# A fused linear-attention and gated-FFN layer: outputs turned by DMA, fp16 output projection, other banks and another order

**Profile.** How to read it: one execution, slowest core, us unless ns; L and a number is a source line. 1 busy time by engine, 2 the same in 40 slices (tenths; PEclk the granted TensorE clock), 3 DMA queues, 4 the chain that set the end, 5 groups by cost and what they waited for, 6 DMA issues and landing times.

```text
span 1189.5 us, 38226 instructions
## 1 busy us (share of the span) xinstructions
PE 1103.7 (93%) x15106; PEld 825.0 (69%) x15106; DVE 911.7 (77%) x2198; ACT 729.6 (61%) x1341; POOL 476.7 (40%) x493
## 2 busy tenths in 40 slices
PE   4799999999999999999999999999999999999996
PEld 3576767767677776767767677677767767677764
DVE  6777778787787877778777777777778787787774
ACT  3566666666666666666666666666666666666663
POOL 5433433433434433434433434433433433434342
PEclk9999999999999999999999999999999999999999
DMA  3011211112121121212112121121212112121121
GB/s 117 15 37 22 49 28 44 28 29 48 24 50 26 25 53 22 49 28 47 24 29 49 22 55 22 22 55 22 49 27 49 23 29 49 22 46 22 23 46 23
DMA packets 137392, 43.12 MB, mean 36 GB/s; under 512 B 110592, under 2 KB 136832, under 8 KB 137216
## 3 DMA queue, kind: packets, MB, share of 16 engines
q1 hardware_dynamic: 137216, 40.68, 15.7%
HBM read 11.08 MB, written 4.19 MB: 13 GB/s over the span
## 4 chain that ended last, share of the span: by engine, by line
PE 76%; DVE 18%; issue 3%; ACT 3%; POOL 0%; DMA 0%; POOLq 0%; ACTq 0%
PE b_s L510 8%; PE b_n L493 8%; PE b_n L477 6%; PE b_oT L542 6%; PE b_s L535 5%; PE b_x L432 5%; PE b_y L432 5%; PE b_x L434 5%; PE b_x L433 5%; DVE o L936 3%; PE b_s L528 3%; PE b_y L434 2%; PE b_y L433 2%; DVE k_lo L958 2%; PE b_q L432 2%
## 5 line engine op out<-in xcount | busy, mean ns | idle before, releaser
L364 POOL TENSOR_TENSOR w_lo<-weights,w_hi 128x512 f16<-128x512 f32 x256 | 297.6, 1163 | 594.5 <-ACT w_hi L746 594.5
L921 DVE SCALAR_TENSOR_TENSOR weights<-b_s,causal 128x512 f32<-128x512 f32 x256 | 176.0, 688 | 87.9 <-PE b_s L510 87.5
L746 ACT ACTIVATE w_hi<-weights 128x512 f16<-128x512 f32 x256 | 160.4, 627 | 131.9 <-DVE weights L921 131.6
L715 ACT ACTIVATE q_sq<-b_q 128x512 f32<-128x512 f32 x128 | 76.5, 598 | 175.9 <-PE b_q L434 175.9
L493 PE MATMUL b_n<-v_hi,k_tok 128*64 128x198 f16 (+2 forms) x1536 | 91.2, 224 | 34.1 <-DVE norm_sq L948 33.9
L936 DVE TENSOR_TENSOR o<-b_s,rden 128x256 f32<-128x256 f32 x256 | 108.7, 425 | 8.8
L953 DVE SCALAR_TENSOR_TENSOR q_lo<-b_q,norm_inv,q_hi 128x512 f16<-128x512 f32 x128 | 95.1, 743 | 18.5 <-ACT q_hi L727 18.5
L535 PE MATMUL b_s<-v_hi,w_hi 128*128 128x66 f16 x1024 | 107.2, 194 | 0.0
L535 PE MATMUL b_s<-v_lo,w_hi 128*128 128x66 f16 x1024 | 106.1, 193 | 0.0
L535 PE MATMUL b_s<-v_hi,w_lo 128*128 128x66 f16 x1024 | 105.4, 193 | 0.0
L493 PEld LDWEIGHTS b_n<-v_hi,k_tok 128*64 128x64 f16 x1536 | 72.7, 108 | 45.2 <-DVE norm_sq L948 44.8
(11 more groups left out here) (175 smaller groups left out, 3313.5 us busy)
## 6 DMA issues: line engine op xcount, KB each, us to landing
x_in<-X SPq DMA_DIRECT2D x16, 256.0 KB, 3.5
x_res<-X SPq DMA_DIRECT2D x16, 256.0 KB, 3.2
out<-out_sb SPq DMA_DIRECT2D x16, 256.0 KB, 2.6
k_tok<-k_hi SPq DMA_TRANSPOSE x128
k_tok<-k_lo SPq DMA_TRANSPOSE x128
vs_rows<-vs_hi SPq DMA_DIRECT2D x96, 1.0 KB
vs_rows<-vs_lo SPq DMA_DIRECT2D x96, 1.0 KB
wv<-WvT SPq DMA_DIRECT2D x1, 512.0 KB, 3.9
```

Source lines behind the costliest of these rows:

```text
L364: pool.tensor_tensor(w_lo[:, h], weights[:, h], w_hi[:, h], ALU.subtract).then_inc(w_lo_ready[h], 1)
L746: act.activation(w_hi[:, h], weights[:, h], ACT.Copy).then_inc(w_hi_ready[h], 1)
L921: dve.scalar_tensor_tensor(out=weights[:, h], in0=b_s[h][:, :].rearrange("p (c q) -> p c q", c=C), scalar=W_SCALE, in1=causal_all, op0=ALU ...
```

**Starting point.**

| | before |
|---|---|
| median of 3 runs | 1191.82 us (1191.37 to 1193.04) |
| profiled execution | 1191.2 us, span 1189.5 us |
| PE busy | 1103.7 us, 93% |
| PE weight loads | 825.0 us, 69% |
| DVE busy | 911.7 us, 77% |
| ACT busy | 729.6 us, 61% |
| POOL busy | 476.7 us, 40% |
| DMA queue q1, share of 16 engines | 15.7% |
| granted TensorE clock | 0.998 of full speed |

**Computes.**

```python
# X (16, 512, 128); Wq, Wk, Wv (1024, 128); Wo (128, 1024); 16 heads of 64
xn = _layernorm(x, axis=-1)
# attention on xn, per head:
qn = jnp.max(jnp.linalg.norm(q, axis=-1), axis=-1)[..., None, None]
kn = jnp.max(jnp.linalg.norm(k, axis=-1), axis=-1)[..., None, None]
q = LIM * q / qn
k = LIM * k / kn
kv = jnp.cumsum(k[..., :, None] * v[..., None, :], axis=2)
num = A0 * jnp.cumsum(v, axis=2) + A1 * jnp.einsum('bhnd,bhnde->bhne', q, kv)
ksum = jnp.cumsum(k, axis=2)
den = A0 * jnp.arange(1, n + 1, dtype=q.dtype) + A1 * jnp.einsum('bhnd,bhnd->bhn', q, ksum)
vh = num / den[..., None]
s = vh @ Wo.T + bo
# FFN on xn, hidden size 384, int weights / 127:
g = _silu((silu(xn @ wg.T) * (xn @ wu.T)) @ wd.T)
x = x + s * g
```

**Modification.**

- The normalised outputs `o` are split into fp16 parts while they are in SBUF (high part ScalarE, low part GpSimd, which was VectorE), and two transposing DMAs turn them. The transposes on TensorE and their bank are gone.
- The output projection takes fp16 operands. For that the rows of Wo are scaled once by powers of two (`scale_wo`, at the start), and the identity that turns the result (`up_diag`) takes the scale back.
- The states go to the bank `b_t` (the former `b_oT`), the FFN products from `b_x` to `b_n`.
- The sums of v stay where they are made: `vs` holds the high parts in rows 0 to 2 and the low parts in rows 32 to 34, and a matmul for each chunk and head picks them with `chunk_pick`. The 192 small DMAs to `vs_rows` are gone. `sum_values` has 64 stationary columns where it had 128.
- The order of the stretches on TensorE, ScalarE, VectorE and GpSimd is another one. The statistics of the layer norm are made some pairs earlier.

```diff
             def norms(n):
...
-                if some(n - 1):
-                    pe.wait_ge(state_hi_ready, n - 1)
-                    pe.wait_ge(state_lo_ready, n - 1)
+                if some(n):
+                    pe.wait_ge(norm_sq_ready, n)
...
+            def sums_before(u):
+                pe.wait_ge(weights_ready, 2 * u + 2)
+                for c in range(1, C):
+                    for h in range(2):
+                        pe.matmul(o_bank(h)[:, c], chunk_pick[:, c - 1], vs[:, (u // NP) % 2, 2 * (u % NP) + h],
+                                  start=(c == 1), stop=False, skip_group_check=True)
+
             def attend_before(u):
-                pe.wait_ge(weights_ready, 2 * u + 2)
-                for h in range(2):
-                    pe.matmul(b_s[h][:, VE:4 * VE], w_ones[:, :],
-                              vs_rows[:, 2 * (u % NP) + h].rearrange("p c e -> p (c e)"),
-                              start=True, stop=False, skip_group_check=True)
...
-            def turn_outputs(u):
-                pe.wait_ge(o_ready, 2 * (u + 1))
-                for c in range(C):
-                    mm = pe.transpose(b_oT[:, c * P:(c + 1) * P], o[:, c].rearrange("p h e -> p (h e)"), ident[:, :])
-                mm.then_inc(oT_ps, 1)
-
             def project_out(u, mixed_before):
                 t = u % NP
-                pe.wait_ge(oT_hi_ready, u + 1)
-                pe.wait_ge(oT_lo_ready, u + 1)
+                pe.wait_ge(oT_hi_in, 16 * (u + 1))
+                pe.wait_ge(oT_lo_in, 16 * (u + 1))
...
-                split_product(b_y[:, :], [w[:, t, :] for w in wo_p], (oT_hi[:, :], oT_lo[:, :]),
+                split_product(b_y[:, :], [w[:, t, :] for w in wo_p], (oT_hi[:, :, :], oT_lo[:, :, :]),
...
             def body(b, first, last):
                 for t in range(NP):
...
                     scores(u)
+                    if t in (1, 3, 5):
+                        pe.wait_ge(silu_h_ready, NF * b + (t + 1) // 2)
+                    if t in (2, 4, 6):
+                        pe.wait_ge(hidden_ready, NF * b + t // 2)
...
                     if more:
                         norms(n)
+
+                    if t < 5 or not last:
+                        pe.wait_ge(v_lo_ready, NP * b + 4 + t)
+                    if t < 4:
+                        values(b, 1, t)
...
+                    states(u, half, pair, NP * b + (4 if t < 4 else 8))
                     if more:
                         spread_norms(n)
+                    sums_before(u)
+
+                    if more:
                         pe.wait_ge(norm_sq_ready, n + 1)
-                    states(u, half, pair, NP * b + (4 if t < 4 else 8))
...
                     attend_before(u)
...
+                    if not (first and t == 0):
+                        project_out(u - 1, b)
                     for h in range(2):
                         attend_own(u, h, half, pair)
 
+                    if t == 1 and not first:
+                        turn_mixed(b - 1)
+                    if t == 2 and not last:
+                        sum_xn(b + 1)
+                    if t == 3 and not last:
+                        turn_xn(b + 1, b_t)
+                    if t in (5, 6) and not last:
+                        sum_values(b + 1, t - 5)
+
...
# ScalarE
-            def copy_oT(u):
-                act.wait_ge(oT_ps, u + 1)
-                if some(u):
-                    act.wait_ge(y_part, u)
-                act.activation(oT_hi[:, :], b_oT[:, :], ACT.Copy).then_inc(oT_hi_ready, 1)
+            def copy_outputs(u):
+                act.wait_ge(o_ready, 2 * (u + 1))
+                if some(u):
+                    act.wait_ge(oT_hi_in, 16 * u)
+                    act.wait_ge(o_lo_ready, u)
+                act.activation(o_hi[:, :, :, :], o[:, :, :, :], ACT.Copy).then_inc(o_hi_ready, 1)
...
                     more = not (last and t == NP - 1)
...
+                    if not (first and t == 0):
+                        copy_outputs(u - 1)
                     if more:
                         square_q(n)
                         square_k(n)
                     copy_weights(u, 0)
-                    if not (first and t == 0):
-                        copy_oT(u - 1)
...
# GpSimd, first in each pair; VectorE's outputs_lo is gone
+            def outputs_lo(u):
+                pool.wait_ge(o_hi_ready, u + 1)
+                if some(u):
+                    pool.wait_ge(oT_lo_in, 16 * u)
+                pool.tensor_tensor(o_lo[:, :, :, :], o[:, :, :, :], o_hi[:, :, :, :], ALU.subtract)\
+                    .then_inc(o_lo_ready, 1)
...
# SyncE, ahead of turn_keys in each pair; move_sums is gone
+            def turn_outputs(u):
+                if some(u):
+                    sp.wait_ge(y_part, u)
+                sp.wait_ge(o_hi_ready, u + 1)
+                sp.dma_start(oT_hi[:, :, :], o_hi[:, :, :, :].rearrange("p c h e -> p (c h e)"), transpose=True)\
+                    .then_inc(oT_hi_in, 16)
+                sp.wait_ge(o_lo_ready, u + 1)
+                sp.dma_start(oT_lo[:, :, :], o_lo[:, :, :, :].rearrange("p c h e -> p (c h e)"), transpose=True)\
+                    .then_inc(oT_lo_in, 16)
```

More of the change, by code:

```diff
@@ L19 @@
 V_LOG = 0
+O_LOG = 8
 Q_SCALE = 64.0
@@ L79, in build @@
         down_diag = sb("down_diag", [P, NP, P], F32R)
+        wo_sq = sb("wo_sq", [P, NP, D])
+        wo_t = sb("wo_t", [P, NP, D])
+        col_sq = sb("col_sq", [P, 1])
+        col_exp = sb("col_exp", [P, 1], I32)
+        col_biased = sb("col_biased", [P, 1], I32)
+        col_half = sb("col_half", [P, 1], I32)
+        col_exp_down = sb("col_exp_down", [P, 1], I32)
+        col_exp_up = sb("col_exp_up", [P, 1], I32)
+        col_down = sb("col_down", [P, 1], I32)
+        col_up = sb("col_up", [P, 1], I32)
+        col_diag = sb("col_diag", [P, P], F32R)
+        up_diag = sb("up_diag", [P, P])
+        bo_t = sb("bo_t", [P, 1])
         ident = sb("ident", [P, P])
@@ L139, in build @@
         o = sb("o", [P, C, 2, DH])
-        oT_hi = sb("oT_hi", [P, N], F32R)
-        oT_lo = sb("oT_lo", [P, N], F32R)
+        o_hi = sb("o_hi", [P, C, 2, DH], F16)
+        o_lo = sb("o_lo", [P, C, 2, DH], F16)
+        oT_hi = sb("oT_hi", [P, C, P], F16)
+        oT_lo = sb("oT_lo", [P, C, P], F16)
         b_s = [pb("b_s0"), pb("b_s1")]
@@ L174, in build @@
         wo_scaled = sem("wo_scaled")
+        wo_sq_ready = sem("wo_sq_ready")
+        col_sq_ps = sem("col_sq_ps")
+        col_step = sem("col_step")
+        col_diag_ready = sem("col_diag_ready")
+        col_ps = sem("col_ps")
+        wo_t_ready = sem("wo_t_ready")
+        out_scale_ready = sem("out_scale_ready")
         ffn_scaled = sem("ffn_scaled")
@@ L274, in store @@
                 sp.dma_start(out_dram[b], out_sb[:, :, :]).then_inc(out_stored, 16)
[L276 to L286, removed]
             def turn_keys(n):
@@ L388, in _ @@
                 pool.memset(before_chunk[:, c, c:3], 1.0).then_inc(pool_const, 1)
+                pool.memset(before_chunk[:, c, 32 + c:32 + 3], 1.0).then_inc(pool_const, 1)
             pool.memset(ones_r[:, :].bitcast(F32), 1.0).then_inc(pool_const, 1)
[L390 to L392 removed]
             pool.memset(v_hi[:, :, :, :, :], 1.0).then_inc(v_filled, 1)
             pool.memset(v_lo[:, :, :, :, :], 0.0).then_inc(v_filled, 1)
[L395 to L396 removed]
+            pool.memset(vs[:, :, :, :], 0.0).then_inc(rows_filled, 1)
+            pool.memset(chunk_rows[:, :, :], 0.0).then_inc(rows_filled, 1)
+            pool.memset(chunk_count[:, :], 0.0).then_inc(rows_filled, 1)
+            pool.wait_ge(rows_filled, 3)
             for c in range(3):
[L398 to L399 removed]
+                for half in range(2):
+                    rows = chunk_rows[32 * half:32 * half + 32, c]
+                    pool.affine_select(out=rows, in_=rows, compare_op=ALU.not_equal, fill=W_SCALE, base=-c,
+                                       pattern=[[0, P]], channel_multiplier=1).then_inc(rows_filled, 1)
+                pool.wait_ge(rows_filled, 3 * (c + 1))
+                pool.affine_select(out=chunk_count[0:32, :], in_=chunk_count[0:32, :], compare_op=ALU.not_equal,
+                                   fill=float(P * (c + 1)), base=-c, pattern=[[0, 1]], channel_multiplier=1)\
+                    .then_inc(rows_filled, 1)
+            pool.wait_ge(rows_filled, 12)
+            pool.tensor_copy(chunk_pick[:, :, :], chunk_rows[:, :, :]).then_inc(rows_ready, 1)
+            for par in range(2):
+                pool.tensor_copy(vs[0:2 * 32, par, :, DH:DH + 1],
+                                 chunk_count[:, :].rearrange("p (h o) -> p h o", o=1).to_broadcast([2 * 32, NH, 1]))\
+                    .then_inc(rows_ready, 1)
             invert_norms(0)
@@ L410, in body @@
                     u = b * NP + t
+                    if not (first and t == 0):
+                        outputs_lo(u - 1)
                     if t in (3, 5, 7):
@@ L416, in body @@
                     split_weights(u, 1)
```

(82 more changed lines are left out.)

173 lines of the change are left out of this document (78 added, 95 removed).

**Outcome.** Change in run time: +2.4%.

The changed kernel takes 1220.97 us (median of 4 runs, 1219.86 to 1223.74), the kernel before 1192.28 us (1191.37 to 1193.04). The ratio is 1.0244, 95% interval 1.0225 to 1.0264: 2.4% slower, 29 us. TensorE is busy for less time and idles more.

The account below looks back on a forecast made before the run. The prediction took TensorE to bound the kernel (1103.7 of 1189.5 us busy). From 1192 us, three terms leaving took 118 and the held norms added 64, giving 1138 us, range 1085 to 1180.

Parts of the forecast that it names:

- the wait for norm_sq: TensorE's 34 us wait ahead of the states, to be filled by the states and sums by row selection: about 30 us less.
- the turned outputs: Four fp32 transposes a pair, 0.59 us on TensorE's chain, go to the DMA queue: 75 us less.
- the held norms: ScalarE makes o_hi before q_sq and k_sq, so TensorE's norms come late: mean 0.5 us a pair, 64 us more.
- fp16: Output projection on TensorE with fp16 operands on both sides: estimated 0.1 us per pair back, 13 us less.
- the terms that leave: On TensorE: the transposes (75 us), the wait for norm_sq (about 30) and the projection's fp16 gain (13), together minus 118 us.
- That TensorE bounds the kernel, and what leaves it counts: TensorE, 1103.7 of 1189.5 us busy: what is taken from it counts nearly in full, unless it is made to wait.
- The strongest way to slower: Normalised half through o_hi, squares and norms to the next normalisation: 1.1 us more each pair, 140 us back, 1214 us; slower 0.11.
- The two more transposing DMAs: DMA queue: each issued in 1.25 us, with some 4 us until the projection, so counted as nothing.

**Why the prediction was wrong.**

The prediction was 1138 us (1085 to 1180), faster; measured were 1221 us, slower.

**The main cause.** The way of the outputs back to TensorE and the order that was made for it cost 46 us, more than the 29 us by which the kernel got slower. The turned outputs now go a longer way: o_hi on ScalarE (0.63 us), o_lo on GpSimd (1.17 us), a transposing DMA (2.5 us from issue to landing), where TensorE had turned them in 0.41 us a pair. The change makes o_hi ahead of the squares of the next pair, and then the norms wait on TensorE. With the squares put first instead, the projection waits for the DMAs, and the kernel takes 1232 us. With the DMAs left out (outputs not turned) and o_hi first it took 1217. Only with the squares first and the two DMAs left out it took 1174.5 us, faster than the kernel before (1192). So each of the two, the order and the DMAs, hides the other's price: taking away one alone gives -4 or +11 us, both together -46.

**Where the 83 us between 1138 and 1221 are.** TensorE's time was cut into stretches, each from the first matmul of one kind to the first of the next. By them the 83 us are: stretches that got longer and were not counted, 73 us; the wait for norm_sq, 34 us; the turned outputs, 21 us; the first pair and the tail, 10 us; against them a gain that was not counted, 31 us, and the held norms, taken 22 us too dear (with 1 us for fp16 this makes 84). Even with the squares first and the DMAs left out the kernel was only 18 us faster than before, where the terms that leave were predicted at 118 us, so the main cause of the slowdown is not the only step that failed.

**That TensorE bounds the kernel, and what leaves it counts.** Right only while nothing new holds it. The stretches that shrank (turning 3.37, own attention 1.06, q and k 0.90, projection 0.88) took 6.2 us per batch less, 99 us, and others took more than that on top.

**Turned outputs, minus 75 us.** Too large: 54 us. The prediction took 0.59 us a pair from the chain of waits. That piece reaches to the end of the last transpose, at 608.01 in that pair, but the next matmul had started at 607.76; from start to start the turning took 0.41 us in most pairs.

**The wait for norm_sq, minus 30 us.** This step failed: plus 4 us. The prediction let the states and the sums by row selection stand in that wait. They do, but the norms come later, so TensorE waits for norm_cols (15.4 us) and for the weights (13.3 us) instead; states, spread and sums together went from 12.08 to 12.32 us per batch. With the squares first, so that the norms were on time, the same three took 10.7 us per batch, some 22 us less than before. A wait filled with other work is only saved if its own producer keeps its time, and the same change made that one late.

**fp16 in the output projection, minus 13 us.** Right: 0.88 us per batch, 14 us.

**The norms held by o_hi, plus 64 us.** The mechanism was right, the size too large. The stretch from the first score to the first norm grew by 61 us, from 6.33 to 10.15 us per batch, which looks like the predicted number. But with the squares first and no wait for them left, it was still 7.50 us: the hold is 42 us of the 61, and 19 us have another cause. The runs without the DMAs give the same price: 1217 us with o_hi first, 1174.5 with the squares first. The strongest way to slower, a closed ring through o_hi that adds 1.1 us to each pair, gave 1214 us at a chance of 0.11; that it comes near 1221 is luck, as the order cost 0.33 us a pair. That such a hold can be much dearer the kernel before shows: with the squares held there behind one more copy on ScalarE, it took 131 us more, 80 of them in that stretch and the rest in the stretches behind. How much of this the copy itself makes was not separated.

**What was not counted.** The prediction has one term that comes, the held norms. This failed too: about 73 us came besides, 19 us behind the scores and 54 us in the values' stretch (+1.17 us per batch), the FFN's (+1.12), the state products' (+0.37), the turn of the result (+0.54) and small ones (+0.16). The values' and the FFN's are mostly constant: the shortest FFN stretch of a pair took 0.87 us, and 0.70 before. Two parts were tested: the waits for the readers of the FFN's bank, moved ahead of the norms in the kernel before, cost 9 us, and the state products' 6 us went with the DMAs left out (3.1 us per batch, 3.05 before), so they are the projection's wait for the turned outputs. For the gaps behind values and FFN the trace names no producer. This is what the weight loads of the states (L534) and of the state products (L571) waited for in the kernel after; "issue" is time in which the engine waited for nothing that the profile shows:

```profile
PEld b_t L534 <- issue: 47.7, 121, 1.0
...
PEld b_s L571 <- issue: 43.3, 124, 0.7
```

What makes them was not tried. The turn of the result is a plain fp32 product with `up_diag` now and no transpose: 0.89 us where the transposes took 0.36, 9 us in all. The Trainium skill, in "Perfetto Trace Analysis", section "Transposes", says to use the transpose for logical transposes and not a standard matmul, as a transpose skips the arithmetic. The trace agrees that the product takes longer, by those numbers; it does not show why, and here the product also takes the scale of Wo back, which a transpose would not. These rows of the two kernels, the operation's durations and records, show it (after, then before):

```profile
L627 PE MATMUL b_t<-up_diag,mixed x128: 275/275/582, 139.3 to 1215.7; 128*128 128x128 f32 x128
```

```profile
L590 PE MATMUL b_oT<-ident,mixed x64: 271/272/421, 128.7 to 1185.6; 128*128 128x128 f32 x64
```

Each takes the same 0.27 us, but the product has 128 records for its 64 matmuls. With 9, 6 and 9 us accounted for, the cause of some 50 of the 73 us stays open.

The first pair and the tail add 10 us: in the first pair the chain of `scale_wo` stands on VectorE, and TensorE waited 1.6 us for its `col_diag`, 2.0 for q_sq and 2.4 for q_lo. From 45 to 65 us, and again in the last 45 us, the granted clock also fell from 2.4 to 1.2 GHz for a part of the time. These rows of the kernel after show the first fall (columns: stretch, its length, busy time and instructions of PE, PEld, DVE, ACT, POOL, granted clock, DMA share, GB/s):

```profile
30.00:45.00 15.00, 10.15 (x51) 6.15 (x51) 8.83 (x21) 5.64 (x10) 3.90 (x3) 1.00 0.04 9
45.00:55.00 10.00, 8.37 (x91) 6.85 (x91) 5.29 (x20) 3.12 (x6) 3.95 (x4) 0.67 0.00 0
55.00:65.00 10.00, 7.53 (x71) 5.14 (x70) 7.21 (x19) 7.88 (x12) 4.97 (x4) 0.65 0.26 48
```

TensorE had been busy for 10.2 of the 15 us ahead of it; in the kernel before it was 11.1 us of the same 15, and the clock stayed at 1.00 up to 75 us. What the clock cost by itself was not separated, but it is bounded: over the whole span it was 0.986 of full speed after and 0.998 before, and the missing 1.4% and 0.2% of the spans are 17 and 2 us, so at most 15 of the 29 us can be the clock's (an estimate from these two means). In the kernel with the squares first and no DMAs it was 0.982, lower still, and that one took 1174.5 us, so the clock doesn't make that difference.

Against these stand 31 us of gain that were not counted either: own attention and the projections of q and k are shorter by 1.96 us per batch. These two waits of the kernel before, 20 us together, are down to 2.4 and 0.8 us:

```profile
PE b_q L432 <- DVE q_lo L953: 12.6, 16, 1.5
...
PE b_s L510 <- DVE o L936: 7.4, 32, 1.6
```

Sum of what was measured, in the order of turned outputs, norm_sq, fp16, scores to norms, other gaps, uncounted gain, first pair and tail: -54 + 4 - 14 + 61 + 54 - 31 + 10 = +30 us, as the span grew by. As the rows are good to 0.1 or 0.2 us per batch, each term is good to 2 or 3 us.

**The two more transposing DMAs, counted as nothing.** Right for the order as it stands (4 us), and misleading: with the squares first they cost 58 us. The prediction set 1.25 us of issue against some 4 us up to the projection. The way is o_hi, o_lo and the landing, 0.63 + 1.17 + 2.5 = 4.3 us, and with the squares ahead of o_hi 5.5 us were read. The Trainium skill, in "VectorE: DVE Perf Modes", section "Rules for kernel authors", says to turn a 128x128 on TensorE if the result may go to PSUM, and by the crossbar DMA otherwise. As far as the runs go they agree: the five orders with the outputs turned by DMA took 1215 to 1235 us, the kernel before, with TensorE turning them, 1192; but other things differ between them too.

**Smaller causes.** With the layer norm's statistics back in the first pair the kernel took 1214.75 us, 6 us less. With o_lo on VectorE it took 1235, so moving that work off GpSimd did not pay in this order; but with the squares first and the projection behind the own attention it took 1217, and TensorE waited 41.6 us for w_lo from GpSimd, the next engine that it has to wait for. Whether some order with turned outputs by DMA beats the kernel before stays open; none of the five tried did.

**What to carry to other kernels.**

Work that leaves the bounding engine for a longer way round is paid in order: draw the ring from an output through its new producers to the next time it is needed, and sum its durations before counting the saving. If the author of a change had to put the new producer ahead of something, price what stands behind it, not only the first wait, and with two causes that can hide each other take both away in one run, since each alone may show nothing. Do not count a wait as saved when the same change makes its producer later. And a changed order has a price of its own: here the stretches behind the scores, the values and the FFN, whose neighbours and waits were moved, took 0.1 to 0.2 us a pair more, some 55 us in all, with no producer named that TensorE waited for.

**What the runs showed of the hardware that was not expected.**

- A transposing DMA of 128x512 fp16 from SBUF to SBUF took 2.5 us from issue to landing (median of 128), and with 256 transposes more, and 192 DMAs of 1 KB less, the queue's share of the 16 engines went from 15.7% to 32.1%. The page of the kernel after (the last column is us from issue to landing):

```profile
k_tok<-k_hi SPq DMA_TRANSPOSE x128, 2.3
k_tok<-k_lo SPq DMA_TRANSPOSE x128, 2.4
oT_hi<-o_hi SPq DMA_TRANSPOSE x128, 2.5
oT_lo<-o_lo SPq DMA_TRANSPOSE x128, 2.5
```

- Waits in TensorE's order, moved ahead of another stretch, where no wait for their producers shows in the profile, cost 0.11 us in five of the seven pairs where they were moved (0.801 to 0.912 us) and nothing in two, 9 us in all.
- On ScalarE, 61% busy, one more copy of 0.63 us a pair together with the wait that holds two squares of 0.6 us behind the outputs cost 131 us of 1190; the copy alone is 80 us of work.
- The granted clock fell to 1.2 GHz for parts of 45 to 65 us and of the last 45 us in the kernel after, and only in the last 5 us in the kernel before.
